# Eight filler matmuls taken out of TensorE's lead-in, in an attention kernel gated by an FFN

**Trace summary.** How to read it: one execution, slowest core, us unless ns; L and a number is a source line. 1 busy time by engine, 2 the same in 40 slices (tenths; PEclk the granted TensorE clock), 3 DMA queues, 4 the chain that set the end, 5 groups by cost and what they waited for, 6 DMA issues and landing times.

```text
span 167.9 us, 2991 instructions; the slowest of 8 cores (165.0 to 167.9 us)
## 1 busy us (share of the span) xinstructions
PE 160.1 (95%) x964; PEld 116.4 (69%) x964; DVE 133.8 (80%) x308; ACT 117.1 (70%) x263; POOL 97.1 (58%) x95
## 2 busy tenths in 40 slices
PE   6999949999999999999999999999999999999992
PEld 5766617885577865795879577678656885798780
DVE  2658999778778998999897869976996989973723
ACT  3479996783799877989776986888796668454100
POOL 3299840031805497437655496298899498888300
PEclk9999995799999999999999999999999999999968
DMA  5897411004304202246061003520210070011001
GB/s 131 225 307 245 130 37 33 0 0 106 81 0 109 82 0 62 50 101 172 0 163 30 2 1 110 145 62 1 63 66 1 1 187 6 14 57 63 4 0 62
DMA packets 7932, 12.22 MB, mean 73 GB/s; under 512 B 2924, under 2 KB 3948, under 8 KB 7916
## 3 DMA queue, kind: packets, MB, share of 16 engines
q1 hardware_dynamic: 7628, 11.76, 26.7%
q10 hardware_dynamic: 288, 0.26, 0.5%
HBM read 5.41 MB, written 0.29 MB: 34 GB/s over the span
## 4 chain that ended last, share of the span: by engine, by line
PE 78%; DVE 9%; POOL 7%; issue 3%; ACT 2%; POOLq 0%; DVEq 0%
PE z_ps L643 15%; PE maxes L603 12%; PE score L626 11%; PE score L627 10%; POOL acc L465 4%; PE proj L495 3%; PE score L510 3%; PE proj L504 3%; PE proj L500 3%; PE proj L558 2%; PE proj L559 2%; PE proj L578 2%; PE proj L560 2%; PE small L653 2%; DVE maxes L900 2%
## 5 line engine op out<-in xcount | busy, mean ns | idle before, releaser
L465 POOL TENSOR_TENSOR acc<-acc,prob 128x768 f32<-128x768 f32 (+5 forms) x44 | 53.3, 1212 | 25.8 <-DVE prob L923 23.0
L780 ACT ACTIVATE prob<-score 128x448 f32<-128x448 f32 (+4 forms) x96 | 44.2, 489 | 20.4 <-PE score L627 19.8
L626 PE MATMUL score<-qs,keys 128*128 128x448 f32 (+7 forms) x128 | 40.2, 331 | 0.0
L627 PE MATMUL score<-qs_b,keys_b 128*128 128x448 f32 (+7 forms) x128 | 37.8, 318 | 0.0
L643 PE MATMUL z_ps<-prob,vals 128*64 128x256 f32 (+7 forms) x240 | 32.8, 406 | 0.0
L626 PEld LDWEIGHTS score<-qs,keys 128*128 128x128 f32 x128 | 24.5, 191 | 8.0 <-issue 4.0
L603 PE MATMUL maxes<-keys,qs 128*128 128x512 f32 (+3 forms) x90 | 26.5, 385 | 0.0
L627 PEld LDWEIGHTS score<-qs_b,keys_b 128*128 128x128 f32 x128 | 24.5, 192 | 1.5
L923 DVE SCALAR_TENSOR_TENSOR prob<-prob,consts_sb 128x128 f32<-128x128 f32 (+1 forms) x56 | 23.6, 455 | 2.3 <-ACT prob L780 2.1
L643 PEld LDWEIGHTS z_ps<-prob,vals 128*64 128x64 f32 x240 | 15.1, 136 | 14.3 <-issue 10.4
L875 DVE TENSOR_TENSOR keys<-proj,keys 64x512 fp32r<-64x512 f32 x30 | 20.7, 689 | 2.5 <-ACT keys L697 2.0
(11 more groups left out here) (122 smaller groups left out, 244.8 us busy)
## 6 DMA issues: line engine op xcount, KB each, us to landing
keys_b<-keys SPq DMA_DIRECT2D x16, 256.0 KB, 3.6
qs<-qs SPq DMA_DIRECT2D x16, 128.0 KB, 2.6
tokens<-recip_rows SPq DMA_DIRECT2D x14, 128.0 KB, 2.8
early<-wqkv SPq DMA_DIRECT2D x3, 384.0 KB, 8.5
wo_sb<-wo SPq DMA_DIRECT2D x1, 512.0 KB, 8.9
tokens<-x ACTq DMA_DIRECT2D x2, 128.0 KB, 3.8
tokens<-x SPq DMA_DIRECT2D x2, 128.0 KB, 3.6
early<-w SPq DMA_DIRECT2D x1, 256.0 KB, 5.4
```

Source lines behind the costliest of these rows:

```text
L465: nc.gpsimd.tensor_tensor(a[:, :, q0:OWN], a[:, :, q0:OWN], prob[:, slot % RING, :, col:col + queries_of(j)], ALU.add)\
L626: mm(dst, keys[p % 3][:, h, tile], qs[p % 3][:, h, seen], start=True, stop=False)
L627: last = mm(dst, keys_b[p % 3][:, h, tile], qs_b[p % 3][:, h, seen], start=False, stop=True)
L780: nc.scalar.activation(prob[:, slot % RING, h, 0:width], score[:, n % 2, 0:width], ACT.Exp)\
```

**Old kernel.**

| what | value |
|---|---|
| time, median of 3 runs | 169.77 us (169.0 to 170.37) |
| the profiled execution's own time | 169.78 us |
| its span, slowest core (core 7) | 167.9 us |
| spans of the cores | 165.0 to 167.9 us |
| granted clock, cores 0 to 7 | 1.000, 0.979, 0.969, 0.979, 0.978, 0.996, 0.996, 0.970 |
| TensorE busy | 160.1 us (95%) |
| VectorE busy | 133.8 us (80%) |
| ScalarE busy | 117.1 us (70%) |
| GpSimd busy | 97.1 us (58%) |

**Task.**

```python
# x: (4, 1024, 128), 16 heads of 64, FFN width 512
xn = _layernorm(x)
k, q, v = (einsum('ihd,bpd->biph', W, xn) for W in (W_K, W_Q, W_V))
scores = tril(einsum('biph,biqh->biqp', k, q)) - 1e10 * (1 - tril(ones))
attn = softmax(scores / sqrt(64))
s = einsum('df,bqf->bqd', W_O, heads_joined(attn @ v))
g = silu(relu(xn @ W1 + b1) @ W2 + b2)
return x + s * g
```

**Change tried.** The eight entries D.0 to D.7 are taken from the first line of TensorE's list. Each ran `keep_warm(1, HALF)`, one float32 matmul of 128x128 on 128x256 of zeros into a score bank, which later scores overwrite. The four at the start (`keep_warm(WARM_UP, HALF)`) stay. The order of the other entries, their waits and the other engines' lists are as they were.

```diff
 ORDER = {
     "pe": [
-        "D.0 D.1 X.0 D.2 D.3 D.4 D.5 D.6 X.1 K.0.0 D.7 Q.0 K.0.1 W1.2 W1.1 B.0.0 B.0.1 W1.3 V.0.1 B.0.2 W1.0 B.0.3",
+        "X.0 X.1 K.0.0 Q.0 K.0.1 W1.2 W1.1 B.0.0 B.0.1 W1.3 V.0.1 B.0.2 W1.0 B.0.3",
```

**Forecast.** The lead-in's chain of hand-offs was taken to bound it, TensorE's matmuls on it from 12.01 us: 1.2 to 2.5 us late by the clock's rise, no slack after, taken as +2.0 us, 171.8 us; range 169.8 to 173.8 us.

**Outcome.** New time over old: 1.0071, so slower.

Without the eight fillers the kernel takes 170.87 us (median of 15 runs, 170.06 to 171.80) against 169.62 us for the kernel before in the same runs: ratio 1.0071, 95% interval 1.0051 to 1.0091, or 1.2 us more. Ratios, their intervals and the mean spans over timed runs leave out the runs in which the cores of one die took clearly longer than the others at a lower clock, such as one of 188.18 us of the kernel before.

The account below looks back on a forecast made before the run.

Parts of the forecast that it names:

- the fillers hold nothing up: Lead-in, between the two token transposes: the fillers end near 9.95 us, last tokens come at 10.34 us; removal gives at most 0.1 us.
- TensorE is at 1.2 GHz at 10 us: Lead-in without fillers: eight opening instructions, then idling about 1.7 us and 2.3 us, leave the clock at 1.2 GHz at 10 us.
- The strongest way to no loss: Lead-in: eight opening instructions raise the clock, idle stretches of 2 us leave it up; about 169.7 us; no separate chance given.
- When the clock returns: Lead-in: 2.4 GHz some 6 us after 10 us, near 16 us; the slowest core likely has the later rise.
- all twelve matmuls from the query projection to the first scores: From 12.01 us, twelve 512-column matmuls before the first scores go from 0.23 to 0.46 us until the clock rises.
- The lateness at the first scores: First scores: 1.2 us late if the clock rises at 16.2 us, 2.5 us if at 18 us or later.
- the first key projection hides its longer time before the query projection: Lead-in: the first key projection's longer time costs nothing, as the query projection behind it waits for data.
- VectorE has no slack and the idle stretch behind it stays: After the first scores: VectorE's nearly back-to-back reductions absorb none of the delay, and TensorE's later idle stretch remains.
- slower by over 1%: Whole kernel time: chance 0.66, against 0.30 for within 1% and 0.04 for faster by over 1%.

**Why the prediction had the direction right and the size too large.**

The main cause is TensorE's clock in the lead-in. Without the fillers TensorE idles 2.1 to 2.6 us before it transposes the second half of the tokens, and every core runs the first projections behind it at 1.2 GHz, 0.43 us for a 512-column matmul in the place of 0.23 us, until 12.5 to 15.1 us: 4 to 11 of the 15 matmuls ahead of the first scores, by core. From the first normalised tokens to the first scores it is then 10.08 us in the place of 9.23 us, 0.85 us more on the mean of the cores. That this stretch carries most of the loss, 0.8 of some 1.1 us by the mean span of all cores, is shown by a pair of kernels in which a later idle stretch was filled with matmuls so that no clock fell between 20 and 40 us: with the eight fillers of the lead-in it took 168.80 us, without them 169.55 us.

Point by point:

- **That the fillers hold nothing up: right, in the kernel before.** The first half of the tokens is transposed and ready 1.60 us after its normalisation begins with the fillers and 1.54 us without; at most 0.1 us had been allowed. It holds only as long as the clock is up: with the two fillers ahead of the first transposes taken out alone, the ten instructions behind them took up to 4.40 us in the place of 2.32, the second transposes started 0.9 us later, and the kernel took 170.59 us against 169.70 us.
- **That TensorE is at 1.2 GHz at 10 us: right on all eight cores, though not as a clock that had never risen.** On cores 0, 2, 3 and 5 the matmuls are at half rate from the start. On the other four the clock had risen, and the granted clock falls to 0.50 between 7.8 us (core 7) and 9.7 us (core 1).
- **The strongest way to no loss, that the eight opening instructions raise the clock and 2 us of idling leave it up: its first half came on those four cores, on two of them only with the first transposes; its second half came on none.** Its support, core 0 of the kernel before with a granted clock of 1.00 throughout, was misread: that core runs its first twelve instructions in 5.47 us, 0.46 us each, which is half rate, with 1.00 shown.

```profile
1.47 5.47 PE L510 MATMUL score<-prob 128*128 128x256 f32 x12 [1.47 <-DVE prob L822]
```

- **When the clock returns: the step that was mis-sized.** It was set at 6 us behind 10 us, so near 16 us, and on the slowest core at 18 us or later. The second transposes start at 9.35 us on the mean, and the matmuls are at 0.23 us again 3.3 us (core 6) to 5.8 us (core 4) behind them. The 6 us came from one core, the slowest return of that trace: on cores 1, 3 and 4 of the kernel before the clock was low for half as long after the same idle stretch (26.4 to 29.8 us on core 1, 24.6 to 31.5 us on core 7). The lateness at the first scores was put at 1.2 to 2.5 us with 2.0 us as the sum; it measured 0.85 us.
- **That all twelve matmuls from the query projection to the first scores go from 0.23 to 0.46 us: too much in three ways.** Half rate is 0.43 us for them. Only 1 to 8 of the twelve ran at it, by core. And of the time that the query projection took before, a part was a wait for VectorE: on core 7 of the kernel before its three matmuls begin at 12.01 us (the row of the chain below) and the next projection at 13.04 us, which is 1.03 us where three times 0.23 is 0.69; on core 4 of the kernel after it is 1.31 us (11.56 to 12.87 us). There half a rate cost 0.3 us, not 0.7. The sum was too high in itself as well: twelve matmuls of 0.46 us from 12.01 us on end at 17.5 us, which is 2.1 us behind 15.45 us and not 2.5 us.

```profile
12.01 0.47 PE proj L495
```

- **That the first key projection hides its longer time before the query projection, which waits for data: only in part.** On most cores of the kernel after, the query projection follows it without a wait, and on the mean of the cores it starts 0.25 us later behind the normalisation than before. That is a good quarter of the 0.85 us.
- **That VectorE has no slack and the idle stretch behind it stays: right.** From the first scores to the end of that idle stretch it is 10.10 us before and 10.11 us after, and the wait is 2.6 us in both.
- **What was left out: the later falls of the clock.** The change shifts where the waits of the later kernel fall. Over the timed runs the mean span grew by 1.08 us, 0.3 us more than the 0.77 us of the pair with the filled stretch, and the intervals leave 0.4 us open. A fall just ahead of the last projections costs 1.33 us on a core, and in the profiled executions five cores had it before and seven after. Whether that comes with the change or by chance of two executions was not settled.

The direction was right, the time of 170.87 us lay in the range of 169.8 to 173.8 us, and the chances leaned too far to "slower by over 1%" (0.66): the loss is 0.7% (0.5 to 0.9%).

The Trainium skill, "TensorE: Matmul & The Clock Gate", section "Part 1: The HAM clock gate", says that what decides about the clock runs freely and doesn't start over with the kernel, so that the moment of the change varies from run to run. The trace agrees: all eight cores of the kernel after issue their first filler at 1.46 or 1.47 us, and the same eight filler instructions take 3.78 us on six cores but 3.67 us on core 4 and 3.40 us on core 7, where the clock rose within them.

**What to carry to other kernels.**

Filler matmuls are worth the difference in rate of the real matmuls that follow them, less what those would have waited anyway; here eight of them bought 0.8 us of the lead-in in a kernel of 170 us. They work as a set: the two that kept the opening work unbroken had the clock up before the next five ran, and without them those five ran wholly or in part at half rate on seven of eight cores and held up the work they were meant to help. When a delay of the clock is sized from a trace, read the return on all cores, not on the slowest alone.

**What the runs showed of the hardware that was not expected.**

- **A granted clock of 1.00 at the start of the records is not proof of 2.4 GHz.** Core 0 of after shows 1.00 in the windows up to 26 us, yet its matmuls are at half rate until 13.7 us. First a window of that core, then its timeline:

```profile
10.50:13.60 3.10, 3.10 (x9) 1.00 0.96 352
```

```profile
12.38 0.63 PE L500 MATMUL proj<-xh,w_lo 128*128 128x512 f32 x1
12.80 0.63 PE L504 MATMUL proj<-xl,w_hi 128*128 128x512 f32 x1
13.23 0.63 PE L495 MATMUL z_ps<-xh,w_hi 128*128 128x512 f32 x1
```

  From start to start it is 0.42 to 0.43 us, the half rate. Four cores (0, 2, 3 and 5) are of this kind in after: their matmuls never reach the full rate before 13 us. It looks as if the record shows 1.00 until its first change. The Trainium skill, "TensorE: Matmul & The Clock Gate", section "Part 1: The HAM clock gate", warns under "HAM trace caveats" that these events have been seen to be unreliable and should be checked against another measure. The trace agrees; the durations, 0.43 us where 1.00 is shown, were that measure here.
- **An idle stretch can take the clock down with a delay, and not on every core.** The same wait of 2.6 us for VectorE's part of the queries of pair 1 lowered the clock at 24.5 or 24.6 us on two cores of before, at 25.9 to 26.5 us on three, and on three not at all. On the three where it fell late, TensorE had been at work again for 1.1 to 1.8 us (since 24.6 to 24.9 us).
